# VectorE waits for the end of its memset of the sums before it issues the one-hots of the second turn

### What does this kernel compute?

```python
# L0: messages = vals[:, None] * wx[col];       segment_sum(messages, row)
# L1: msg = concat([x[row], edge_attr]) @ W1 + b1; segment_sum(msg, col)
# L2, twice:
w = edge_weight / jnp.maximum(deg, 1e-12)[dst]
agg = jax.ops.segment_sum(w[:, None] * x[src], dst, num_segments=x.shape[0])
# L3, three steps:
t = jnp.einsum('nd,kod->kno', h, W_et) + b_et[:, None, :]
a = jax.ops.segment_sum(t[etypes, src], dst, num_segments=n_nodes)
h = _gru_cell(a, h, W_ih, b_ih, W_hh, b_hh)
```

### What does the change do?

After the memsets at the head of each pass VectorE waits on their semaphores. In the first pass it waits for both memsets, in the other five for that of acc. `PAD` is 3, so the counts waited for are those that the memset itself completes. `turn(1)` begins with loads of four node offsets from SBUF to registers (`nodes(0)`), which now stand behind the wait; so do the one-hots of its slots 0 to 3.

```diff
                         if features:
                             v.memset(aux[0:DE + 1, HOT:NT * P + GN], 0.0).then_inc(feat_added, 1)
                             v.sem_inc(feat_added, PAD)
+                            v.wait_ge(feat_added, PAD + 1)
+                        v.wait_ge(added, (ph - 1) * ADDS + (PAD + 1))
                     g = None if first else group_of(p - 1)
                     now[0] = p - 1
                     turn(p * 2 + 1, False,
```

### What did one profiled run look like?

The page is one execution under the profiler, slowest core; times in us unless marked ns, Lnnn a source line. Parts: engine busy times, 40 slices in busy tenths (PEclk is TensorE's granted clock), DMA queues, the critical chain, the costliest instruction groups (busy, mean ns, idle before and its releaser), DMA issues. The chain is left out here.

```text
span 12885.5 us, 166462 instructions
## 1 busy us (share of the span) xinstructions
PE 9625.4 (75%) x37162; PEld 5869.8 (46%) x37163; DVE 4892.2 (38%) x18947; ACT 1747.4 (14%) x4400; POOL 8987.1 (70%) x8364
## 2 busy tenths in 40 slices
PE   5777777788667777555555666599996999789995
PEld 3444444322465555443434444344443444445553
DVE  3333333555233333333334444333333333334443
ACT  1111111222220000000000111011110000012221
POOL 1888888877207777677776777577775777767774
PEclk7555555777788888677767777799998999899997
DMA  8999899899885555344434555388874888567773
GB/s 292 228 220 221 219 222 220 130 112 116 173 174 119 122 121 119 79 109 109 109 90 122 141 142 141 112 254 252 253 241 141 253 253 254 183 194 234 234 232 113
DMA packets 2877809, 2271.87 MB, mean 176 GB/s; under 512 B 1207747, under 2 KB 2650944, under 8 KB 2877478
## 3 DMA queue, kind: packets, MB, share of 16 engines
q1 hardware_dynamic: 2402284, 1630.55, 42.6%
q0 software_dynamic: 443536, 623.45, 25.0%
q10 hardware_dynamic: 31722, 15.04, 0.4%
HBM read 1536.88 MB, written 760.24 MB: 178 GB/s over the span
## 5 line engine op out<-in xcount | busy, mean ns | idle before, releaser
L1662 PE MATMUL bank<-work 128*128 128x512 f32 x4704 | 2136.3, 597 | 129.4 <-DMA work<-t_pairs 84.9
L1085 POOL DMA_INDIRECT ring<-t_types,stage x1692 | 1632.1, 965 | 762.3 <-issue 504.1
L1060 POOL DMA_INDIRECT t_sums<-ring,stage x1124 | 1744.3, 1552 | 447.8 <-issue 265.0
L2177 DVE TENSOR_TENSOR acc<-acc,bank 128x128 f32 x1686 | 483.3, 287 | 3913.1 <-PE bank L1682 3824.2
L1085 POOL DMA_INDIRECT ring<-t_x,stage x1128 | 1088.7, 965 | 933.5 <-ACT stage L1279 594.7
L1682 PE MATMUL bank<-ring 128*128 128x128 f32 x6768 | 1090.7, 312 | 688.9 <-DMA ring<-t_x,stage 321.0
L1682 PEld LDWEIGHTS bank<-ring 128*128 128x128 f32 x6768 | 980.2, 218 | 1069.9 <-issue 462.5
L1662 PEld LDWEIGHTS bank<-work 128*128 128x128 f32 x4704 | 853.3, 191 | 1002.0 <-issue 852.3
L1085 POOL DMA_INDIRECT more_rows<-t_types,stage x840 | 831.0, 989 | 256.0 <-issue 255.4
L2200 DVE TENSOR_SCALAR ring<-iota_f,meta_low 128x128 f32<-128x128 f32 x4496 | 1008.0, 301 | 0.0
L1537 PE MATMUL bank<-aux 128*128 128x128 f32 x2248 | 522.3, 407 | 555.6 <-ACT aux L1211 554.9
(11 more groups left out here) (330 smaller groups left out, 14560.3 us busy)
## 6 DMA issues: line engine op xcount, KB each, us to landing
work<-t_pairs SPq DMA_DIRECT2D x588, 1024.0 KB
t_pairs<-acc SPq DMA_DIRECT2D x560, 640.0 KB
work<-t_pairs SPq DMA_DIRECT2D x588, 256.0 KB
t_types<-work SPq DMA_DIRECT2D x216, 512.0 KB, 7.4
work<-t_types SPq DMA_DIRECT2D x294, 256.0 KB
aux<-t_pairs SPq DMA_DIRECT2D x196, 256.0 KB, 4.7
work<-t_x SPq DMA_DIRECT2D x108, 256.0 KB
ring<-t_types,stage POOLq DMA_INDIRECT x1692
```

What stands on the lines that cost most here:

```text
L1060: pool.indirect_dma_start(TAB[k], bass.IndirectOffsetOnAxis(ap=stage[:, u:u + 1], axis=0), msg[:, u, :], None, compute_op=ALU.add).then_in ...
L1085: pool.indirect_dma_start(gathered[par][u], None, table, bass.IndirectOffsetOnAxis(ap=stage[:, par * U + u:par * U + u + 1], axis=0)).then ...
L1662: mm = pe.matmul(o, dense_t[:, tile, k_ * D:(k_ + 1) * D], dense_b[:, half, :, k_ * HALF:(k_ + 1) * HALF], start=first and k_ == 0, stop=e ...
L2177: v.tensor_tensor(into, into, bank[q][:, 0:P], ALU.add).then_inc(added, 1)
```

### How fast was the old version?

| | |
|---|---|
| time, median of 3 | 12868.93 us (12866.12 to 12874.16) |
| the profiled execution's own time | 12887.27 us |
| its span | 12885.5 us |
| PE busy | 9625.4 us (75%) |
| POOL busy | 8987.1 us (70%) |
| DVE busy | 4892.2 us (38%) |
| ACT busy | 1747.4 us (14%) |
| mean granted TensorE clock | 0.809 of full speed |

### What was expected?

The prediction took the head of a pass to be bound by GpSimd's gathers and their landing, not VectorE. A delay of 0.1 to 3 us in sum on 12869 us gave 12870 us, range 12859 to 12884.

### Did it help?

The kernel needs nearly the same time, 0.48% less.

The kernel takes 12807.15 us (median of 5, 12799.48 to 12814.49) where the one before takes 12868.93 us: ratio 0.9952, 95% interval 0.9937 to 0.9966. It is faster by 62 us, about 0.5%, where no change was forecast.

A forecast was written before the change was run, and what follows sets the result against it.

The forecast's parts named there:

- The head of a pass is bound by the gathers and not by VectorE: Head of a pass, where the change acts: GpSimd's gathers and their landing bind; TensorE takes the first one-hot about 6 us later.
- The wait costs VectorE a few tenths of a microsecond, at most 2.72 us: Six times, once a pass: overlap, semaphore round trip and register loads delay the one-hots, likely a few tenths, at most 2.72 us.
- In five passes a later one-hot costs nothing, since TensorE needs it some 6 us later: In five passes the delay lies inside about 6 us of slack before the first product needing the one-hots; cost nothing.
- The change removes no work, the one-hots run behind the memset anyhow, and so the sum is 0.1 to 3 us: VectorE executes in order; only the first pass's delay may reach the path, in sum 0.1 to 3 us of 12869.
- The gather of 8.94 us: Last pass, gather ending 0.89 us after the memset: if held until the delayed one-hots end, 5.1 us a pass, 12899 us.
- The chance of faster by over 0.2%, 0.03: Whole kernel: chance 0.03 of faster by over 0.2%, against 0.91 within 0.2% and 0.06 slower by over 0.2%.

### Why was the prediction wrong?

The main cause: in the kernel before, one of GpSimd's gathers at the head of every pass stood still until VectorE's memset was over (in the first pass the second of two memsets), because the plain one-hot next in line behind the memset already kept it out; the wait takes the one-hot out of the line. In passes 2 to 6 the first gather took 13.84, 12.41, 11.38, 10.02 and 8.94 us before and 0.94 to 0.95 us after, and its end comes 52.9 us earlier in all, counted from the memset's start. Those five passes are 51.7 us shorter, and with the first pass (a held gather of 13.48 us) all six are 57.9 us shorter, against 62 us measured from median to median.

- *The head of a pass is bound by the gathers and not by VectorE*: right, and it was the key. When GpSimd was made to wait for the memset itself, with VectorE as in the faster kernel, the kernel took 12892.48 us, a ratio of 1.0005 to the kernel before. (The ratios of this section go by 12881.27 us, the median of the kernel before in the runs taken together with these kernels.) It holds over the whole pass, and so the microseconds lost at the head were not made up later: in the traces before and after, no two successive gathers of a pass have more than 0.32 us between them, and after the change the 1124 gathers of a pass run for 1411 to 1435 us on end, in passes of 1452 to 1535 us. GpSimd's busy share of 70% hides this, as the 0.3 us between two gathers do not count as busy.
- *The wait costs VectorE a few tenths of a microsecond, at most 2.72 us*: right. The one-hots start 0.44 us after the memset's end, where they had started 0.08 us ahead of it, and 0.03 us after it where the register loads stand ahead of the wait. The 2.72 us were a loose bound, and by the last section they are probably the memset's own time.
- *In five passes a later one-hot costs nothing, since TensorE needs it some 6 us later*: right in what it concludes, wrong in what it reads. The product at 11359.70 us, which it took for the first one with these one-hots, belongs to the turn before; its one-hots were written ahead of the memset, at 11336.77 us. The first with the later one-hots comes at 11367.92 us, 14.1 us behind the last of them, as the rows below this list show. That they cost nothing is shown by passes 2 to 6: 7488.3 us together with the wait, and 7488.3 us with a small memset in its place, where the one-hots start 0.06 us ahead of the memset's end. In the first pass the first product with them comes 0.8 us later after the memset's start (25.45 us against 24.66), and the pass is still 6.2 us shorter.
- *The change removes no work, the one-hots run behind the memset anyhow, and so the sum is 0.1 to 3 us*: this step failed. It counted what the wait does to VectorE's own order and took an instruction that has not begun to be without effect on other engines. In place of a loss of 0.1 to 3 us, 62 us were gained. With a memset of 128x16 put behind the long one, and no wait at all, the kernel took 12821.32 us, ratio 0.9956.
- *The gather of 8.94 us*: the prediction looked at this row and used it only for a slower end, in which the gather holds on until the delayed one-hots are done and 30 us are lost. Instead the first gathers of passes 2 to 6 ended 8.2 us or more ahead of the memset's end. The row held the clue: a gather of its group on the page takes 0.965 us on average, and the long one ended with the memset. What held it should have been asked. That the memset itself did not hold it stood in the trace too: in the first pass nine gathers of 0.94 to 1.00 us ran during the memset of acc, behind which stood another memset.
- *The chance of faster by over 0.2%, 0.03*: far too low for a change that touches an engine beside the one that sets the pace.

The rows of the kernel before for the third step:

```profile
11336.77 0.87 DVE L2200 TENSOR_SCALAR ring<-iota_f,meta_low 128x128 f32<-128x128 f32 x4
...
11367.92 1.95 PE L1682 MATMUL bank<-ring,more_rows 128*128 128x128 f32 x16
```

That the one-hots' form matters, and not the loads or the wait as such, was tested. With the register loads left behind the memset and only the one-hots behind the wait the kernel took 12810.74 us (0.9940). With the one-hots of four passes in an accumulating form, and no wait, these four passes became 10.0 to 11.8 us shorter, and the two others moved by 0.6 us or less.

The Trainium skill, page SBUF — State Buffer, section Who interferes with whom, has VectorE's tensor_scalar, without the form that also writes out its accumulator, among the instructions that can contend with GpSimd, when their operands let them run in a two-port mode, for a pair of SBUF ports that the two engines share. It has an instruction with at most one SBUF input outside the two-port modes not contend. The traces agree on which forms do so: the plain one-hot held gathers for up to 13.84 us, the accumulating one and the memset did not. That the one-hot runs in such a mode and that the ports are what is held is the page's account; no run here shows it. The section also says of such a mode that "Whoever issues first gets the shared pair for the whole instruction". Here the hold was far longer than the instruction: twelve one-hots took 2.35 us in the last pass before, and a gather took 8.94 us from a time at which, by the trace, none of them had begun.

### What carries over to other kernels?

Look at what stands next in line behind a long VectorE instruction while GpSimd has DMAs to start: here a plain fp32 tensor_scalar from SBUF to SBUF, in line behind a memset, stopped GpSimd's indirect DMAs for the rest of the memset's time. A wait on the memset's own semaphore freed GpSimd at a cost of about half a microsecond of VectorE's time a pass, a small memset between at next to none. In a trace the sign is one GpSimd row of several times its group's mean that ends with a VectorE instruction; ask of such a row what held it before you use it as a given. And look at the gaps between an engine's instructions before you call it idle by its busy share.

### What did the runs show of the hardware beyond that?

- An instruction that VectorE has not begun by its record, and that is next in line, can hold another engine for as long as the instruction in front of it runs: the plain one-hot held gathers of 8.94 to 13.84 us, and with a memset of 128x16 ahead of it all took 0.94 to 1.00 us there. Once the one-hots ran, they held no gather up that a trace could show: in the last pass before, a gather from 11352.70 us took 0.94 us beside one-hots that ran until 11353.78 us. Before, the hold lasted until 0.9 us after the memset's end, about the length of one free gather (0.94 us).
- The memset probably works before its record begins; this is read from sizes and was not tested. All six memsets of 13312 elements have 2.72 us of idle time ahead that nothing explains and 11.15 us of record, 13.87 us together. The one of 12288 elements, which follows another with only a semaphore's increment between, has 2.50 and 10.30 us, 12.80 us together. Both parts grow with the size: 0.20 and 0.84 ns for an element, 1.04 ns together. The memset of 128x16 had no such idle time ahead. In pass 2 of the kernel before, the held gather began 1.80 us ahead of the memset's recorded start, and it ended as ever 0.89 us after the memset:

```profile
5343.70 13.84 POOL L1085 DMA_INDIRECT ring<-t_x,stage  x1 [60.01 <-ACT stage L1279]
5345.50 11.15 DVE L2215 MEMSET acc<- 128x13312 f32 x1 [2.72 <-issue]
```

The Trainium skill, page VectorE: DVE Perf Modes, section Zero memsets can be issued as uint32 (trn2), has a memset take one cycle per element; the traces agree in that both memsets take the same time for an element, 0.84 ns by the records alone and 1.04 ns with the idle time ahead.
